# One of four attention heads moved from VectorE to TensorE in the edge pass of a graph attention layer

### Which function is being tuned?

```python
xl = (x @ Wl).reshape(n, heads, ch)
xr = (x @ Wr).reshape(n, heads, ch)
g = xl[src] + xr[dst]
e = jnp.einsum('ehc,hc->eh', jax.nn.leaky_relu(g, NEG), att)      # NEG = 0.2
e_max = jax.ops.segment_max(e, dst, num_segments=n)
p = jnp.exp(e - e_max[dst])
denom = jax.ops.segment_sum(p, dst, num_segments=n)
alpha = p / denom[dst]
out = jax.ops.segment_sum(alpha[:, :, None] * xl[src], dst, num_segments=n)
...
h = jax.nn.relu(gatv2_conv(x, src, dst, W1l, W1r, a1, b1, HEADS, HID, True))    # 4 heads of 128
return gatv2_conv(h, src, dst, W2l, W2r, a2, b2, 1, OUT, False)                 # 1 head of 256
```

### Which lines change?

`by_pe` becomes 1 for the first pass. VectorE takes three heads: max, multiplication and reduction are 768 wide instead of 1024. For the fourth head TensorE transposes `T` and `G` into PSUM and accumulates there, so that it holds the transposed sum; ScalarE copies that to SBUF through a Relu (128x256); TensorE multiplies by the head's attention column and leaves two numbers for each partition in PSUM, and VectorE copies them to its scores. `larger` has one buffer instead of six, with a drain ahead of the max in both passes; ScalarE negates three heads; the order on ScalarE and TensorE within a row is another. The fourth head no longer has `T` taken off, so its target-side linear part is scaled by 0.2.

```diff
-        larger = ph.sb("larger", [P, MR, K, F])
-        turned = ph.sb("turned", [P, 2, K, max(by_pe, 1), P])
+        larger = ph.sb("larger", [P, K, HD * f])
+        turned = ph.sb("turned", [P, 2, max(by_pe, 1), K, P])
+        ident_k = ph.sb("ident_k", [P, K, P])
...
                 def flatten(r):
                     act.wait_ge(flipped, r + 1)
                     if r >= 2:
                         act.wait_ge(attended, r - 1)
-                    act.activation(turned[:, r % 2].rearrange("p k h e -> p (k h e)"), psum_m[:, 0:K * by_pe * P],
-                                   ACT.Copy).then_inc(flat_ready, 1)
+                    act.activation(turned[:, r % 2].rearrange("p h k e -> p (h k e)"), psum_m[:, 0:K * by_pe * P],
+                                   ACT.Relu).then_inc(flat_ready, 1)
...
                 for r in range(R + 5):
+                    if by_pe and r < R:
+                        flatten(r)
                     if r + 2 < R:
                         negate(r + 2)
-                    if by_pe and r < R:
-                        flatten(r)
...
                 def flip(r):
-                    pe.wait_ge(maxed, r + 1)
+                    pe.wait_ge(gathered[r % RING], 16 * (K + 1) * (r // RING + 1))
                     if r:
                         pe.wait_ge(flat_ready, r)
-                    for k in range(K):
-                        for h in range(by_pe):
-                            at = (k * by_pe + h) * P
-                            last = pe.transpose(psum_m[:, at:at + P], larger[:, r % MR, k, (HD + h) * f:(HD + h + 1) * f],
-                                                C.ident[:])
+                    for h in range(by_pe):
+                        at, of = h * K * P, (HD + h) * (f + 1)
+                        pe.matmul(psum_m[:, at:at + K * P], T[:, r % RING, of:of + f],
+                                  ident_k[:].rearrange("p k n -> p (k n)"), start=True, stop=False)
+                        for k in range(K):
+                            last = pe.matmul(psum_m[:, at + k * P:at + (k + 1) * P], G[:, r % RING, k, of:of + f],
+                                             C.ident[:], start=False, stop=(k == K - 1))
...
                 for r in range(R + 6):
+                    if by_pe and 1 <= r <= R:
+                        attend(r - 1)
+                    if by_pe and r < R:
+                        flip(r)
                     if r >= 6:
                         add_slots(r - 6)
-                    if by_pe and r < R:
-                        flip(r)
-                    if by_pe and 1 <= r <= R:
-                        attend(r - 1)
...
                 def compare(r):
+                    mine = larger[:]
                     v.wait_ge(t_ready, r + 1)
-                    if by_pe and r >= MR:
-                        v.wait_ge(flipped, r - MR + 1)
-                    v.tensor_tensor(larger[:, r % MR].rearrange("p k (h f) -> p k h f", h=H),
-                                    G[:, r % RING].rearrange("p k (h g) -> p k h g", h=H)[:, :, :, 0:f],
-                                    wide(minus_t[:, r % 2, 0:F].rearrange("p (h f) -> p h f", h=H), 1, K),
+                    v.drain()
+                    v.tensor_tensor(mine.rearrange("p k (h f) -> p k h f", h=HD),
+                                    G[:, r % RING].rearrange("p k (h g) -> p k h g", h=H)[:, :, 0:HD, 0:f],
+                                    wide(minus_t[:, r % 2, 0:HD * f].rearrange("p (h f) -> p h f", h=HD), 1, K),
                                     ALU.max).then_inc(maxed, 1)
                     v.drain()
-                    mine = larger[:, r % MR, :, 0:HD * f]
...
-                    if by_pe and 1 <= r <= R:
-                        take(r - 1)
+                    if by_pe and 2 <= r <= R + 1:
+                        take(r - 2)
...
-                                     linear_part(att1[:, k * D:(k + 1) * D], 2, slope if side == 0 else 1.0),
+                                     linear_part(att1[:, k * D:(k + 1) * D], 2, slope if side == 0 or k else 1.0,
+                                                 2 if side == 0 else 1),
...
-                                    for k in range(2)], att=(att1, cols1, 0))
+                                    for k in range(2)], att=(att1, cols1, 1))
```

More of the change, by code:

```diff
@@ L811, in joint_rows @@
     HD, HP = H - by_pe, H // NP_
-    CH, RING, MR, WR, SR = 3, 12, 6, 6, 4
+    CH, RING, WR, SR = 3, 12, 6, 4
     chunks = [(s, min(CH, R - s)) for s in range(0, R, CH)]
@@ L832, in joint_rows @@
         gathered, stored = ph.sem_ring("gathered", RING), ph.sem_ring("stored", SR)
+        have_ident = ph.sem("have_ident")
         t_ready, maxed, flipped, flat_ready, attended, taken, scored, powered, weighed_made, summed, state_made = (
@@ L857, in negate @@
                         act.wait_ge(maxed, r - 1)
-                    act.activation(minus_t[:, r % 2, 0:F].rearrange("p (h f) -> p h f", h=H),
-                                   T[:, r % RING, :].rearrange("p (h g) -> p h g", h=H)[:, :, 0:f], ACT.Copy,
+                    act.activation(minus_t[:, r % 2, 0:HD * f].rearrange("p (h f) -> p h f", h=HD),
+                                   T[:, r % RING, :].rearrange("p (h g) -> p h g", h=H)[:, 0:HD, 0:f], ACT.Copy,
                                    scale=-1.0).then_inc(t_ready, 1)
@@ L918, in attend @@
                             at = k * by_pe + h
-                            last = pe.matmul(psum_e[:, at:at + 1], turned[:, r % 2, k, h, :],
+                            last = pe.matmul(psum_e[:, at:at + 1], turned[:, r % 2, h, k, :],
                                              att_cols[:, HD + h:HD + h + 1], start=True, stop=True)
@@ L933, in add_slots @@
                     last.then_inc(summed, 1)
+                if by_pe:
+                    pe.wait_ge(have_ident, 1)
                 for r in range(R + 6):
+                    if by_pe and 1 <= r <= R:
+                        attend(r - 1)
+                    if by_pe and r < R:
+                        flip(r)
                     if r >= 6:
                         add_slots(r - 6)
-                    if by_pe and r < R:
-                        flip(r)
-                    if by_pe and 1 <= r <= R:
-                        attend(r - 1)
             @block.vector
@@ L946, in _ @@
                 v.memset(top[:, 0, :], -MASKED / 10)
+                if by_pe:
+                    v.tensor_copy(ident_k[:], wide(C.ident[:], 1, K)).then_inc(have_ident, 1)
                 def compare(r):
+                    mine = larger[:]
                     v.wait_ge(t_ready, r + 1)
-                    if by_pe and r >= MR:
-                        v.wait_ge(flipped, r - MR + 1)
-                    v.tensor_tensor(larger[:, r % MR].rearrange("p k (h f) -> p k h f", h=H),
-                                    G[:, r % RING].rearrange("p k (h g) -> p k h g", h=H)[:, :, :, 0:f],
-                                    wide(minus_t[:, r % 2, 0:F].rearrange("p (h f) -> p h f", h=H), 1, K),
+                    v.drain()
+                    v.tensor_tensor(mine.rearrange("p k (h f) -> p k h f", h=HD),
+                                    G[:, r % RING].rearrange("p k (h g) -> p k h g", h=H)[:, :, 0:HD, 0:f],
+                                    wide(minus_t[:, r % 2, 0:HD * f].rearrange("p (h f) -> p h f", h=HD), 1, K),
                                     ALU.max).then_inc(maxed, 1)
                     v.drain()
-                    mine = larger[:, r % MR, :, 0:HD * f]
                     v.tensor_tensor(mine, mine, wide(att_row[:, 0:HD * f], 1, K), ALU.mult)
@@ L2387, in build, with linear_part @@
         slope = 0.2
-        def linear_part(att, H, factor):
+        def linear_part(att, H, factor, scaled):
             def scores(v, r, scratch):
@@ L2398, in scores @@
                     v.drain()
-                    v.tensor_scalar(own[:, :, :, D // H], own[:, :, :, D // H], factor, None, ALU.mult)
+                    v.tensor_scalar(own[:, :, H - scaled:H, D // H], own[:, :, H - scaled:H, D // H], factor, None, ALU.mult)
             return scores
@@ L2414, in build @@
             edge_pass(nc, C, both, [ToTable(hidden[:, k * D:(k + 1) * D], D, bias=bias1[:, k * D:(k + 1) * D])
-                                    for k in range(2)], att=(att1, cols1, 0))
+                                    for k in range(2)], att=(att1, cols1, 1))
             with turned(cols=2 * D, table=hidden, norm=False) as xT:
-                project(nc, C, xT, [(a[f"L3_gnn_{name}"], None, linear_part(att2[:], 1, slope if side == 0 else 1.0),
+                project(nc, C, xT, [(a[f"L3_gnn_{name}"], None, linear_part(att2[:], 1, slope if side == 0 else 1.0, 1),
                                      [(singles[side], 0, D + 1)])
```

### Where does the old version spend its time?

How to read it: one execution, slowest core, us unless ns; L and a number is a source line. 1 busy time by engine, 2 the same in 40 slices (tenths; PEclk the granted TensorE clock), 3 DMA queues, 4 the chain that set the end, 5 groups by cost and what they waited for, 6 DMA issues and landing times. The chain is left out here.

```text
span 10034.5 us, 99416 instructions
## 1 busy us (share of the span) xinstructions
PE 5473.5 (55%) x20113; PEld 4056.9 (40%) x20113; DVE 5555.2 (55%) x14651; ACT 2989.6 (30%) x8992; POOL 4984.9 (50%) x5076
## 2 busy tenths in 40 slices
PE   1333664745527766766763234774555546555496
PEld 1332433634426434444432233773333334223385
DVE  8664664558763112122127444468888875777432
ACT  1002871110013332333320046324555522333121
POOL 0775762157501774774764757105444433777301
PEclk9998776867758667667665555897777767555698
DMA  1322652545401553554541111016666643554254
GB/s 60 51 48 64 160 153 91 176 117 158 124 16 44 157 158 116 158 151 122 158 144 40 35 12 13 21 45 182 177 176 176 178 120 114 136 135 131 91 180 148
DMA packets 754668, 1137.96 MB, mean 113 GB/s; under 512 B 179239, under 2 KB 569050, under 8 KB 753850
## 3 DMA queue, kind: packets, MB, share of 16 engines
q0 software_dynamic: 245568, 612.79, 23.2%
q1 hardware_dynamic: 508666, 520.67, 16.3%
HBM read 798.04 MB, written 334.92 MB: 113 GB/s over the span
## 5 line engine op out<-in xcount | busy, mean ns | idle before, releaser
L930 PE MATMUL psum_s<-weighed,ident 128*128 128x258 f32 (+1 forms) x2652 | 1122.2, 585 | 1115.7 <-DVE state L1005 626.2
L598 POOL DMA_INDIRECT G<-l_mixed,src_main x1326 | 1255.9, 947 | 844.5 <-POOLq L68 441.3
L621 PE MATMUL psum<-weighed,ident 128*128 128x256 f32 x2652 | 1175.3, 590 | 530.1 <-ACT weighed L610 527.4
L930 PEld LDWEIGHTS psum_s<-weighed,ident 128*128 128x128 f32 x2652 | 716.5, 288 | 1521.0 <-ACT weighed L882 1374.1
L716 PE MATMUL psum<-weighed,ident 128*128 128x260 f32 (+2 forms) x2380 | 854.2, 517 | 767.4 <-DVE state L781 343.9
L621 PEld LDWEIGHTS psum<-weighed,ident 128*128 128x128 f32 x2652 | 672.6, 280 | 1031.5 <-ACT weighed L610 937.9
L634 DVE SCALAR_TENSOR_TENSOR state<-state,cont_main,psum 128x256 f32<-128x256 f32 x660 | 317.2, 481 | 1334.9 <-PE psum L621 1334.9
L716 PEld LDWEIGHTS psum<-weighed,ident 128*128 128x128 f32 x2380 | 610.5, 291 | 1010.7 <-issue 389.7
L847 POOL DMA_INDIRECT G<-l_left,src_main x884 | 883.3, 999 | 269.4 <-issue 269.4
L684 POOL DMA_INDIRECT G<-l_source,src_main x884 | 839.2, 949 | 281.8 <-issue 238.6
L610 ACT ACTIVATE weighed<-G,weight_main 128x256 f32<-128x256 f32 x1326 | 601.0, 500 | 1103.5 <-DMA G<-l_mixed,src_main 1103.5
(11 more groups left out here) (413 smaller groups left out, 10689.4 us busy)
## 6 DMA issues: line engine op xcount, KB each, us to landing
run<-state SPq DMA_DIRECT2D x663, 128.0 KB, 1.9
run<-state SPq DMA_DIRECT2D x442, 129.0 KB, 3.2
w1s<-in_L_ffn_w SPq DMA_DIRECT2D x32, 1024.0 KB
w2s<-in_L_ffn_w SPq DMA_DIRECT2D x32, 1024.0 KB, 6.1
run<-state SPq DMA_DIRECT2D x221, 132.0 KB, 2.0
run<-state SPq DMA_DIRECT2D x221, 130.0 KB, 3.3
run<-state SPq DMA_DIRECT2D x221, 128.5 KB, 2.1
rows_i<-in_dst_rows SPq DMA_DIRECT2D x56, 448.0 KB, 4.7
```

What stands on the lines that cost most here:

```text
L598: pool.indirect_dma_start(out=G[:, r % RING, k, :], out_offset=None, in_=e.source, in_offset=bass.IndirectOffsetOnAxis(ap=g.src[:, r * K + ...
L621: last = pe.matmul(psum[:, r % WR, 0:F], C.ident[:], weighed[:, r % WR, k, :], start=(k == 0), stop=(k == K - 1))
L930: last = pe.matmul(psum_s[:, r % 2, part, 0:w], C.ident[:], weighed[:, r % WR, k, part * w:(part + 1) * w], start=(k == 0), stop=(k == K - 1))
```

### How fast was the old version?

| what | value |
|---|---|
| median of three runs | 10035.18 us (10021.96 to 10039.56) |
| the profiled execution: time, span | 10036.3 us, 10034.5 us |
| mean granted TensorE clock over the span | 0.713 of full |
| 512-feature pass, 7300 to 7500 us: busy VectorE, ScalarE, TensorE, GpSimd | 178.49, 101.47, 103.24, 99.78 us |
| granted clock in that stretch | 0.73 |
| second pass, 8400 to 9270 us: busy VectorE, ScalarE, TensorE, GpSimd | 675.62, 286.04, 444.34, 656.60 us |
| granted clock in that stretch | 0.51 |

### What happened to the run time?

The edit saved 0.52% of the run time.

| what | before | after |
|---|---|---|
| median of the timed runs | 10036.93 us | 9984.69 us |
| range of the runs | 10021.96 to 10041.47 us | 9975.73 to 9993.92 us |
| span of the profiled execution | 10034.5 us | 9982.9 us |
| first pass, first max to the copy of the last state | 1334.9 us | 1268.3 us |
| second pass, first state to the copy of the last one | 841.9 us | 858.3 us |

The ratio is 0.9948, with a 95% interval of 0.9935 to 0.9961: the kernel became 0.5% faster. The span fell by 51.6 us. The first pass gained 66.6 us, the second lost 16.4 us, and all the rest together gained 1.4 us.

What follows compares the result with a forecast made beforehand. VectorE was taken to bound the 512-feature pass: 0.45 us a row net, about 100 us at most, less 30 us for TensorE's clock, stated as about 65 us gain. Predicted 9970 us, between 9925 and 10055 us.

Steps and rivals of the forecast that it cites:

- what the forecast called the most: 512-feature pass: VectorE's net saving of 0.45 us a row, so about 100 us at most.
- The price of a 768-wide instruction: VectorE, 512-feature pass: estimated 0.95 us against 1.216 us at 1024; three save 0.80 us a row, 177 us over 221 rows.
- What VectorE gets in return: Added to VectorE per 512-feature row: copying two scores from PSUM, 0.25 us with its wait, and a drain, about 0.1 us.
- The loss to TensorE's clock: 512-feature pass: denser TensorE should be granted more clock, but some rows will still wait; 30 us taken off.
- TensorE's price: 512-feature pass: new matmuls add 2.3 us at full clock, 4.3 at half; in all 4.3 us a row against 8.1.
- The second pass: 256-feature pass: gets the drain alone, about 0.1 us ahead of each max; by the table VectorE has room there.
- The rival: 512-feature pass: clock stays low, TensorE's 8.1 us replaces 6.07 in a third of rows; kernel near 10120 us; slower: 0.21.

### Why was the prediction right, and where two errors met?

The forecast was 9970 us and faster; 9984.69 us was measured, a gain of about 52 us where 65 had been forecast. The main cause is as foreseen: VectorE set the pace of the 512-feature pass, and its three wide instructions became a quarter narrower. With the fourth head's work on TensorE and ScalarE left out altogether, the pass fell from 1334.9 to 1212.0 us: 122.9 us, VectorE's own gain. Of these 56.3 us were given back to the fourth head's work on TensorE and ScalarE in the same pass, and 16.4 us in the next one. Together 122.9 - 56.3 - 16.4 = 50.2 us, and the span fell by 51.6 us. The mechanism was foreseen, but that the total came so close is in part luck: VectorE's gain was 23 us above what the forecast called the most, and the two losses were 43 us above what it took off. (Its own terms, 100 less 30, give 70 us and not 65.)

- **The price of a 768-wide instruction** was estimated at 0.95 us between those of 512 and 1024; it took 0.95 us. Three of them saved 176 us of busy time, as forecast (177 us).
- **What VectorE gets in return** was mis-sized in two terms that offset each other in part. The copy was put at 0.25 us with its wait; it takes 0.15 us and starts under the tail of the reduction, so that the way from the reduction to the state fell from 1.39 us to 1.20 us although the reduction is 0.27 us shorter, a price of about 0.1 us. The drain ahead of the max was put at 0.1 us; the way from the state to the next max rose from 1.04 to 1.22 us, a price of 0.18 us. With the clock kept up, an ordinary row without waits takes 4.50 us where 4.6 was forecast, and the gain of VectorE alone was 123 us where 100 was the forecast bound.
- **The loss to TensorE's clock** was the step that fell short: 30 us were taken off, 56.3 us were lost. TensorE's price had even been set too high: a row takes it 3.2 us at full clock and 5.8 us when it is mostly at half, not 4.3 and 8.1. What the step missed is when the half clock comes. In each softmax row TensorE is done early and idles some 2.1 to 4.3 us until VectorE has copied the previous scores. It then begins the following row at 0.50 of full clock, or falls to it within that row, with the scores and transposes ahead of the slots that VectorE is waiting for. This repeats about every third row: VectorE waited 76 times for the slots, 77.7 us in all. Filling that idle stretch with six useless matmuls raised the granted clock of the pass from 0.79 to 0.97, cut the waits to 15.2 us and the pass from 1268.3 to 1221.0 us. More work in the same order took less time, so the drop in the clock is shown to be what takes the time, 47 of the 56 us.
- **The second pass** was said to have room for the drain on VectorE. VectorE does have it (674 us busy of 858.5 us), but the pass became 16.4 us longer: 857.8 to 858.8 us in four kernels with the drain, 841.9 and 843.7 us in the two without (in one of them the drain was taken out of this pass alone). The forecast looked at the busy share of the engine that got the drain, and not at what else depends on when that engine works: the gathers, which set this pass, last longer if they start during a multiplication of VectorE, and the drain puts that multiplication 0.18 us later against them: 45.1 us of such delay against 28.4 us before.
- **The rival**, a clock that stays low and a kernel at 10120 us, did not come: the granted clock of the pass rose from 0.72 to 0.79. Nor does its figure follow from its terms: a row of 8.1 us in place of 6.07 us in a third of 221 rows adds some 150 us, and with the saving gone that is about 10185 us.

The forecast put nothing on the order of TensorE's work within a row. Yet the change depends on it, at least with ScalarE's order as it is. With the slots put back ahead of the scores and transposes, TensorE and ScalarE took turns, a row took 9.1 us, VectorE waited 702.9 us for the scores, and the kernel took 10717.73 us. The price of work that moves to an engine isn't only its duration, but also which work of other engines now stands behind it.

### What carries over to other kernels?

When work moves to TensorE from an engine that sets the pace, price it at the clock that is granted behind TensorE's longest idle stretch of the repeating pattern, since that is the row that waits; if the pattern has such a stretch, matmuls that only fill it can pay (here 47 us of a pass of 1268 us). Place the new work so that what another engine waits for comes first: two engines that pass a row back and forth can overlap in one order and take turns in another (here a pass of 1268 us against 2006 us). And a change in a shared helper has to be priced in each pass that calls it, by what that pass is set by, even where the engine that it touches has time to spare.

### What did the runs show of the hardware?

- One long pause in three rows was enough to lower the granted clock: with TensorE idle for 3.84 us ahead of a row it was at 0.50 as that row began, and where filling matmuls left 1.33 us of the pause it stayed up (0.97 over the pass, against 0.79).
- A drain ahead of an instruction that VectorE could otherwise start under the tail of the one before cost 0.18 us a row (state to next max 1.04 to 1.22 us in the first pass, 0.40 to 0.57 us in the second), and a small copy from PSUM between two large instructions about 0.1 us.
- A gather that GpSimd starts while VectorE multiplies two SBUF tiles was held until about 0.12 us before the multiplication ended: 1.74 us for one that otherwise takes 0.95 us. So 0.18 us more on VectorE in each row made a pass that the gathers set 16.4 us longer, although VectorE had time to spare.
